# The four transposes of a tile's dispatched rows issued on float32r views

## Chip, cores, metric

One core of a Trainium2 chip. The metric is the device time of the whole kernel in microseconds, lower is better.

## What is computed

A layer on x of shape (4, 512, 512), float32: a layer norm, then the sum of x, an attention branch (convolution of three taps, q/k/v, 16 heads over blocks of 128 tokens, output projections) and a mixture of experts. The change is in the last:

```python
logits = xt @ gate_w.T                      # 2048 tokens, 8 experts
top_vals, top_idx = jax.lax.top_k(softmax(logits), 2)
h1 = jnp.einsum('th,efh->tef', xt, w1)      # h = 512, f = 800
h3 = jnp.einsum('th,efh->tef', xt, w3)
act = jax.nn.silu(h1) * h3
expert_out = jnp.einsum('tef,ehf->teh', act, w2)
y = jnp.einsum('te,teh->th', w_full, expert_out)
```

## The kernel before

Three stages run one after another. `front` normalises x, routes the tokens, scatters their rows by expert into the DRAM tensor `dispatched_rows`, and computes the first batch's attention. `experts_block` works through 39 tiles of 128 dispatched rows, tiles of one expert behind one another. `back` computes the attention of the other batches and adds the expert rows. Engines are synchronised by semaphores written out by hand, and each engine's order is the order of its program.

A float32 matrix product of the experts is made of three float32r matmuls (`three_passes`, lines 86 to 88): both operands are split into a high half, rounded to float32r, and a low half, the remainder. Weights come by SyncE's queue into `shared`; POOL (from the second expert on) makes `whi` (L1078) and `wlo` (L1085) of them, one expert ahead of TensorE, and waits for `y_done` of the last tile that uses the slot.

Per tile n TensorE's order is: `up` part 0 (24 matmuls of 384 columns, stationary `xTh` or `xTl`, moving `whi` or `wlo`), seven transposes of the previous tile's activations (L1190), `up` part 1 (24 matmuls of 416 columns), the four transposes of the rows of tile n + 1 (L1168, `transpose_rows(n + 2)`; each turns 128 x 128 of `xrow` and writes a quarter of the PSUM bank `tX`), and `down` of the previous tile (18 matmuls of 512 columns and one more, L1203). `transpose_rows` waits for `row_loaded`. Behind it ScalarE copies the bank into `xTh` (L1243) and only then issues the load of the next rows into `xrow` (L1239, ScalarE's queue), and VectorE writes `xTl` as the bank less `xTh` (L1319). In the call of a transpose the rows are the stationary operand, loaded by the PEld instruction, and `ident`, an identity matrix of 128 x 128, is the moving one. The profile names the moving operand first: `bank<-ident,xrow`.

`ident` is written once by POOL at the start (L732, L737) and is also used by the transposes of the front (L324, L783, L800), of the attention (L471) and of the activations (L1190).

Of the kernel before, what the change touches and what calls it, by code (L numbers as in the profile page):

```python
# [20 lines left out]
F32 = mybir.dt.float32  # L21
F32R = mybir.dt.float32r
I32 = mybir.dt.int32
U32 = mybir.dt.uint32
ALU = mybir.AluOpType
# [3 lines left out]
P = 128  # L29
BATCH, LEN, DM = 4, 512, 512  # L30
# [60 lines left out]
def aligned(at):  # L91

    return -(-at // 32) * 32
# [13 lines left out]
def build(nc, x, conv_w, columns, wq, wk, wv, bv, wo, proj_w, proj_b, gate, experts, out):  # L107
    xn_d = nc.dram_tensor("xn_rows", [TOK, DM], F32, kind="Internal").ap()
    xg_d = nc.dram_tensor("dispatched_rows", [SLOTS + NPAD * P, DM], F32, kind="Internal").ap()
    y_d = nc.dram_tensor("expert_rows", [SLOTS, DM], F32, kind="Internal").ap()  # L110
    base_d = nc.dram_tensor("first_attention", [LEN, DM], F32, kind="Internal").ap()
    ctx = ExitStack()
    with ctx:
        def keep(name, shape, dt=F32):
            return ctx.enter_context(nc.sbuf_tensor(name, shape, dt))


        t = dict(
            ident=keep("ident", [P, P]),
            slot=keep("slot", [P, TOPK, NT], I32),  # L120
            gates=keep("gates", [P, TOPK, NT]),
            tile_waits=keep("tile_waits", [1, EXPERT_TILES], I32),
            tile_slots=keep("tile_slots", [1, EXPERT_TILES], I32),
            released=keep("released", [1, NE + 1], I32),


            qkvh=keep("second_qkvh", [P, PROJ, LEN], F32R),
            qkvl=keep("second_qkvl", [P, PROJ, LEN], F32R),

            columns=keep("columns_s", [P, COLUMNS]),  # L130
            bvb=keep("bvb", [P, H * DH]),
            shared_at=aligned(nc.sbuf_base),

            shared=keep("shared", [P, 2, RAWW]),
        )


        t["first_raw"] = nc.alloc_sbuf_tensor_at("first_raw", [P, PIECE_AT[FIRST]], F32, offset=nc.sbuf_base)

        t["cw_at"] = aligned(nc.sbuf_base) + 4 * (2 * HP * LEN + HP * W + 2 * DM)  # L140
        t["pw_at"] = t["cw_at"] + 4 * (2 * TAPS * DC * NO + 2 * DC * LP + TPB * H * DH + HP * LEN)
        t["cw"] = nc.alloc_sbuf_tensor_at("last_cw", [P, 2, TAPS * DC, NO], F32R, offset=t["cw_at"])
        t["pw"] = nc.alloc_sbuf_tensor_at("last_pw", [P, PROJ, 2, H * DH], F32R, offset=t["pw_at"])
        for slot, at, size in ((1, t["cw_at"], 2 * TAPS * DC * NO), (3, t["pw_at"], 2 * PROJ * H * DH)):
            assert nc.sbuf_base + 4 * slot * WCOLS <= at and at + 4 * size <= nc.sbuf_base + 4 * (slot + 1) * WCOLS

        t["base_stored"] = [ctx.enter_context(nc.semaphore(f"base_stored{i}")) for i in range(2)]
        t["y_stored"] = ctx.enter_context(nc.semaphore("y_stored"))
        t["first_loaded"] = ctx.enter_context(nc.semaphore("first_loaded"))
        banks = [ctx.enter_context(nc.psum_tensor(f"bank{i}", [P, 512], F32)) for i in range(8)]  # L150
        weights = (conv_w, columns, wq, wk, wv, bv, wo, proj_w, proj_b)
        front(nc, t, banks, x, gate, weights, experts, xn_d, xg_d, base_d)
        experts_block(nc, t, banks, experts, (conv_w, wq, wk, wv), xg_d, y_d)
        back(nc, t, banks, x, weights, xn_d, y_d, base_d, out)

# [487 lines left out]
def front(nc, t, banks, x, gate, weights, experts, xn_d, xg_d, base_d):  # L643
# [5 lines left out]
    with ctx:  # L649
# [6 lines left out]
        ident, slot, gates = t["ident"], t["slot"], t["gates"]  # L656
# [24 lines left out]
        base = nc.alloc_sbuf_tensor_at("base", [P, 2, DM], F32, offset=A.vh_at)  # L681
# [47 lines left out]
        @block.gpsimd  # L729
        def _(pool):  # L730
            g = nc.gpsimd
            g.memset(ident[:], 0.0).then_inc(consts, 1)  # L732
            g.memset(less[:], 0.0).then_inc(consts, 1)
            g.memset(ones[:], 1.0).then_inc(consts, 1)
            g.memset(zrow[:], 0.0).then_inc(consts, 1)
            pool.wait_ge(consts, 2)
            g.affine_select(out=ident[:], in_=ident[:], compare_op=ALU.not_equal, fill=1.0, base=0,  # L737
                            pattern=[[-1, P]], channel_multiplier=1).then_inc(consts, 1)

            g.affine_select(out=less[:], in_=less[:], compare_op=ALU.is_ge, fill=1.0, base=0,  # L740
                            pattern=[[-1, P]], channel_multiplier=1).then_inc(consts, 1)
            ok = dict(allow_small_or_imprecise_dtypes=True)
            g.iota(lane[:], [[1, 1]], base=0, channel_multiplier=1, **ok).then_inc(consts, 1)
            g.iota(eno[:], [[1, NE]], base=-NE, channel_multiplier=0, **ok).then_inc(consts, 1)
            g.iota(dumps[:], [[P, NPAD]], base=DUMP, channel_multiplier=1, **ok).then_inc(consts, 1)
            g.iota(tails[:], [[P, SPARE]], base=0, channel_multiplier=1, **ok).then_inc(consts, 1)
            g.iota(tileno[:], [[1, EXPERT_TILES]], base=0, channel_multiplier=0, **ok).then_inc(consts, 1)
            A.constants(pool)
            for n in range(WSPLITS):
                A.lo_piece(g, n)  # L750

            pool.wait_ge(routed, 1)
            for j in range(NPAD):
                g.indirect_dma_start(xg_d[:, :], bass.IndirectOffsetOnAxis(ap=pads[:, j:j + 1].bitcast(U32), axis=0),
                                     zrow[:], None).then_inc(padded, 16)
            for i in range(NT):
                for k in range(TOPK):
                    g.indirect_dma_start(xg_d[:, :],
                                         bass.IndirectOffsetOnAxis(ap=slot[:, k, i:i + 1].bitcast(U32), axis=0),
                                         xb[:, i, :], None).then_inc(sent, 16)  # L760
            pool.wait_ge(padded, 16 * NPAD)
            pool.wait_ge(sent, 16 * TOPK * NT)
# [263 lines left out]
def experts_block(nc, t, banks, experts, attention_weights, xg_d, y_d):  # L1026
# [3 lines left out]
    with ctx:  # L1030
        def sb(name, shape, dt=F32):
            return ctx.enter_context(nc.sbuf_tensor(name, shape, dt))

        def sem(name):
            return ctx.enter_context(nc.semaphore(name))

        ident, tile_waits, tile_slots, released = t["ident"], t["tile_waits"], t["tile_slots"], t["released"]
# [1 line left out]


        whi, wlo = sb("whi", [P, 2 * WCOLS], F32R), sb("wlo", [P, 2 * WCOLS], F32R)
        xrow = sb("xrow", [P, DM])
        xTh, xTl = sb("xTh", [P, DC, P], F32R), sb("xTl", [P, DC, P], F32R)
        silu, act = sb("silu", [P, FF]), sb("act", [P, AC * P])

# [3 lines left out]
        hA1, hA3, hB1, hB3, tA, tB, tX, yP = banks  # L1049
# [4 lines left out]
        row_loaded = sem("row_loaded")  # L1054
# [107 lines left out]
        def _(pe):  # L1162
            mm = nc.tensor.matmul
            def transpose_rows(n):

                pe.wait_ge(row_loaded, n * 16)
                for c in range(DC):
                    last = nc.tensor.transpose(tX[:, c * P:(c + 1) * P], xrow[:, c * P:(c + 1) * P], ident[:])  # L1168
                last.then_inc(xT_done, 1)

            def up(n, part, base, at):
# [40 lines left out]
            def tile(n, before=True, after=True):  # L1212

                base, at = place(n)
                pe.wait_ge(xT_hi, n + 1)
                pe.wait_ge(xT_lo, n + 1)
                up(n, 0, base, at)
                if before:
                    transpose_act(n)
                up(n, 1, base, at)  # L1220
                if after:
                    transpose_rows(n + 2)
                if before:
                    down(n, *place(n - 1))

            transpose_rows(1)
            tile(0, before=False)
            tile(1)
# [7 lines left out]
        def _(a):  # L1236
            s = nc.scalar
            def load_rows(n):
                a.dma_start(xrow[:], xg_d[bass.ds(n * P, P), :]).then_inc(row_loaded, 16)  # L1239

            def hi_xT(n):
                a.wait_ge(xT_done, n)
# [24 lines left out]
            def tile(n, before=True, after=True, fetch=True):  # L1267
                gate_part(n, 0)
                if before:
                    hi_aT(n)  # L1270
                gate_part(n, 1)
                if after:
                    hi_xT(n + 2)
                    if fetch:
                        load_rows(n + 2)
                if before:
                    store_y(n)

            load_rows(0)
            a.wait_ge(t["first_loaded"], 16 * FIRST)  # L1280
            for i in range(FIRST):
# [283 lines left out]
```

## Time and profile before

| | |
|---|---|
| Median of 3 runs | 1002.66 us (999.02 to 1004.2) |
| Span of the profiled execution | 994.9 us |
| TensorE matmul busy (PE) | 924.4 us, 93% |
| TensorE weight load busy (PEld) | 805.9 us, 81% |
| GpSimd (POOL) | 488.0 us, 49% |
| VectorE (DVE) | 414.2 us, 42% |
| ScalarE (ACT) | 326.9 us, 33% |
| DMA, mean over the span | 112 GB/s |

The rows come from one profiled execution. Matmuls are pipelined and their records overlap, so that the distance between starts, not the recorded length, is what one of them takes. The timeline merges equal instructions: its second number is the time from the first one's start to the last one's end, and "x4" their count. PEld is the load of a stationary operand, which runs beside the matmul before it. L12 is line 12 of the kernel.

### The profile page before, as it was taken

The numbers are of one execution on the slowest core, as the hardware profiler recorded it, in microseconds if no ns is written. First come the engines' busy times: TensorE is split into PE (matmuls) and PEld (weight loads), VectorE is DVE, ScalarE is ACT, GpSimd is POOL, SyncE is SP. The second block draws the span as 40 slices with busy tenths as digits, with TensorE's granted clock in tenths as the row PEclk, the third lists the DMA queues.
The fourth block names the chain that finished last, engine by engine and source line by source line (L and its number), as shares of the span: only waits on it lengthen the run. The fifth ranks groups of instructions, "written<-read, shape, count | busy, mean of one in ns | idle before, by whom it ended". The sixth has DMA issues, their size and how long they took to land. (4 is left out here: it accounts for less than half of the span.)

```text
span 994.9 us, 17826 instructions
## 1 busy us (share of the span) xinstructions
PE 924.4 (93%) x5592; PEld 805.9 (81%) x5593; DVE 414.2 (42%) x740; ACT 326.9 (33%) x905; POOL 488.0 (49%) x347
## 2 busy tenths in 40 slices
PE   3699997899999999999999999999979899899877
PEld 2477775899999999999999999999967687677655
DVE  6835883512221222122222212221216864983793
ACT  4315662422221222122212222221215544552483
POOL 3505760570921912909309275450005775776675
PEclk9899999899999999999999999999999999999999
DMA  9303547351531521534314344231005025112311
GB/s 340 107 19 138 202 182 273 125 177 32 170 107 42 171 95 45 179 95 152 125 38 168 103 139 138 67 102 42 22 32 170 22 65 190 42 42 95 117 44 64
DMA packets 41824, 111.35 MB, mean 112 GB/s; under 512 B 4864, under 2 KB 9984, under 8 KB 41792
## 3 DMA queue, kind: packets, MB, share of 16 engines
q1 hardware_dynamic: 22128, 64.52, 19.1%
q0 software_dynamic: 7280, 23.86, 7.1%
q10 hardware_dynamic: 12384, 22.55, 6.9%
q8 instruction: 19, 0.31, 0.1%
q14 instruction: 13, 0.11, 0.0%
HBM read 81.03 MB, written 29.88 MB: 111 GB/s over the span
## 5 line engine op out<-in xcount | busy, mean ns | idle before, releaser
L86 PE MATMUL bank<-whi,xTh 128*128 x624 | 218.8, 351 | 3.5 <-DVE xTl L1319 3.5
L88 PE MATMUL bank<-whi,xTl 128*128 x624 | 215.5, 345 | 0.0
L87 PE MATMUL bank<-wlo,xTh 128*128 x624 | 215.0, 345 | 0.0
L1078 POOL CAST whi<-shared 128x1536 fp32r<-128x1536 f32 (+2 forms) x49 | 67.5, 1378 | 237.3 <-PE bank L1203 197.0
L1314 DVE TENSOR_TENSOR act<-silu,bank 128x384 f32<-128x384 f32 x78 | 43.0, 551 | 301.8 <-PE bank L1190 301.7
L1085 POOL TENSOR_TENSOR wlo<-shared,whi 128x1536 fp32r<-128x1536 f32 (+1 forms) x42 | 150.9, 3593 | 3.4
L1256 ACT ACTIVATE silu<-bank 128x384 f32<-128x384 f32 x78 | 39.4, 505 | 275.1 <-PE bank L88 275.1
L86 PEld LDWEIGHTS bank<-whi,xTh 128*128 128x128 f32 x624 | 118.2, 189 | 6.3 <-issue 4.2
L87 PEld LDWEIGHTS bank<-wlo,xTh 128*128 128x128 f32 x624 | 118.3, 190 | 2.5
L88 PEld LDWEIGHTS bank<-whi,xTl 128*128 128x128 f32 x624 | 117.8, 189 | 0.6
L86 PE MATMUL bank<-whi,aTh 128*128 x234 | 95.4, 408 | 3.0 <-DVE aTh L1329 3.0
L88 PE MATMUL bank<-whi,aTl 128*128 x234 | 92.5, 395 | 0.0
L87 PE MATMUL bank<-wlo,aTh 128*128 x234 | 92.3, 394 | 0.0
L512 ACT ACTIVATE b_s<-b_s,b_nmax 128x128 f32<-128x128 f32 x192 | 74.3, 389 | 25.2 <-DVE b_nmax L552 25.1
L1263 ACT ACTIVATE ysb<-bank 128x512 f32<-128x512 f32 x39 | 23.3, 598 | 155.1 <-PE bank L1203 155.1
L1435 POOL TENSOR_SCALAR ye<-ye,gate 128x512 f32<-128x512 f32 x32 | 52.1, 1634 | 25.4 <-DMA ye<-expert_rows,idx 25.4
L1311 DVE TENSOR_TENSOR act<-silu,bank 128x128 f32<-128x128 f32 x39 | 11.3, 289 | 108.1 <-ACT silu L1256 108.1
L86 PEld LDWEIGHTS bank<-whi,aTh 128*128 128x128 f32 x234 | 44.0, 188 | 11.8 <-issue 3.2
L88 PEld LDWEIGHTS bank<-whi,aTl 128*128 128x128 f32 x234 | 43.9, 188 | 10.3
L87 PEld LDWEIGHTS bank<-wlo,aTh 128*128 128x128 f32 x234 | 44.1, 188 | 9.0
L1426 POOL DMA_INDIRECT ye<-expert_rows,idx x32 | 35.3, 1102 | 18.1 <-POOL gate L1423 13.2
L305 POOL MEMSET b_mask<- 128x128 f32 x1 | 0.2, 204 | 83.9 <-POOLq L1030 83.9
(245 smaller groups left out, 1728.8 us busy)
## 6 DMA issues: line engine op xcount, KB each, us to landing
shared<-in_experts SPq DMA_DIRECT2D x28, 768.0 KB, 4.3
shared<-in_experts SPq DMA_DIRECT2D x14, 832.0 KB, 4.4
xrow<-dispatched_rows ACTq DMA_DIRECT2D x39, 256.0 KB, 2.7
expert_rows<-ysb ACTq DMA_DIRECT2D x39, 256.0 KB, 2.0
xb<-in_x SPq DMA_DIRECT2D x4, 1024.0 KB, 8.2
first_raw<-in_experts SPq DMA_DIRECT2D x4, 768.0 KB, 8.7
res<-in_x SPq DMA_DIRECT2D x12, 256.0 KB, 3.8
out<-res SPq DMA_DIRECT2D x12, 256.0 KB, 2.3
```

The source lines that it names most:

```text
L86: nc.tensor.matmul(out, hi, rhi, start=first, stop=False)
L87: nc.tensor.matmul(out, hi, rlo, start=False, stop=False)
L88: return nc.tensor.matmul(out, lo, rhi, start=False, stop=last)
L512: last = self.nc.scalar.activation(self.s[:, g % RINGS, j, :], self.s[:, g % RINGS, j, :], ACT.Exp, bias=self.nmax[:, g % RINGS, j:j + 1], ...
L1078: return eng.activation(dst, src, ACT.Copy) if eng is nc.scalar else eng.tensor_copy(dst, src)
L1085: return eng.tensor_tensor((wlo if i < NPC - 1 else whi)[rows, at], source(i, half, rows), whi[rows, at].bitcast(F32), ALU.subtract)
L1256: s.activation(silu[:, f0:f0 + f], (hA1, hB1)[part][:, 0:f], ACT.Silu).then_inc((siluA, siluB)[part], 1)
L1263: s.activation(ysb[:], yP[:], ACT.Copy).then_inc(y_copied, 1)
L1311: v.tensor_tensor(act[:, FF - FLAST:].rearrange("p (r c) -> p r c", c=FLAST), silu[:, FF - FLAST:FF].unsqueeze(1).to_broadcast(four), hB3[ ...
L1314: v.tensor_tensor(act[:, f0:f0 + f], silu[:, f0:f0 + f], (hA3, hB3)[part][:, 0:f], ALU.mult)\
L1426: g.indirect_dma_start(ye[:, k, :], None, y_d[:, :], bass.IndirectOffsetOnAxis(ap=idx[:, k:k + 1].bitcast(U32), axis=0))\
L1435: g.tensor_scalar(ye[:, k, :], ye[:, k, :], gate[:, k:k + 1], None, ALU.mult).then_inc(scaled, 1)
```

## The change

The identity is allocated as float32r under the name `identr`, and `ident` becomes a float32 view of the same memory, used by all other transposes. The affine select that writes the diagonal writes through the float32r tensor. The rows' buffer `xrow` is allocated as float32r, and its load is issued on a float32 view of it. The four transposes of L1168 take the float32r buffer, the float32r identity and a float32r view of the PSUM bank. The readers of the bank are as before.

```diff
-            ident=keep("ident", [P, P]),
+            identr=keep("ident", [P, P], F32R),
...
+        t["ident"] = t["identr"][:].bitcast(F32)
...
-            g.affine_select(out=ident[:], in_=ident[:], compare_op=ALU.not_equal, fill=1.0, base=0,
+            g.affine_select(out=t["identr"][:], in_=ident[:], compare_op=ALU.not_equal, fill=1.0, base=0,
                             pattern=[[-1, P]], channel_multiplier=1).then_inc(consts, 1)
...
-        xrow = sb("xrow", [P, DM])
+        xrow = sb("xrow", [P, DM], F32R)
...
                 for c in range(DC):
-                    last = nc.tensor.transpose(tX[:, c * P:(c + 1) * P], xrow[:, c * P:(c + 1) * P], ident[:])
+                    last = nc.tensor.transpose(tX[:, c * P:(c + 1) * P].bitcast(F32R), xrow[:, c * P:(c + 1) * P],
+                                               t["identr"][:])
                 last.then_inc(xT_done, 1)
...
-                a.dma_start(xrow[:], xg_d[bass.ds(n * P, P), :]).then_inc(row_loaded, 16)
+                a.dma_start(xrow[:].bitcast(F32), xg_d[bass.ds(n * P, P), :]).then_inc(row_loaded, 16)
```

## Rows read from the trace of the kernel before

**Rows 1.** the page: busy time; and the granted clock of PE in 40 slices.

```profile
PE 924.4 (93%) x5592; PEld 805.9 (81%) x5593; DVE 414.2 (42%) x740; ACT 326.9 (33%) x905; POOL 488.0 (49%) x347
...
PEclk9899999899999999999999999999999999999999
```

**Rows 2.** busy time by windows: 400 to 700 us; then sum and mean of five tiles.

```profile
core 0: us, PE busy (x) PEld busy (x) DVE busy (x) ACT busy (x) POOL busy (x), PEclk, DMA share, GB/s
...
400.00:700.00 300.00, 300.00 (x1632) 279.10 (x1631) 67.59 (x147) 65.22 (x126) 145.15 (x65) 1.00 0.33 109
...
sum 71.65, PE 71.65 PEld 66.75 DVE 16.10 ACT 15.53 POOL 40.73; mean PE 14.33 PEld 13.35 DVE 3.22 ACT 3.11 POOL 8.15
```

**Rows 3.** who waited for whom, 170 to 720 us: us in total, times, longest us.

```profile
DVE act L1314 <- PE bank L1190: 293.7, 37, 8.0
...
POOL whi L1078 <- PE bank L1203: 197.0, 6, 39.3
...
PE bank L1168 <- DMA xrow<-dispatched_rows: 5.4, 1, 5.4
...
PE bank L86 <- DVE xTl L1319: 3.5, 2, 1.8
```

**Rows 4.** timeline of PE: start us, length us, line, out<-in, count.

```profile
400.03 0.35 PE L88 MATMUL bank<-whi,xTl 128*128 x1
400.22 0.60 PE L1168 MATMUL bank<-ident,xrow 128*128 128x128 f32 x4
400.58 0.47 PE L86 MATMUL bank<-whi,aTh 128*128 x1
400.89 0.39 PE L87 MATMUL bank<-wlo,aTh 128*128 x1
401.12 0.40 PE L88 MATMUL bank<-whi,aTl 128*128 x1
```

**Rows 5.** the same stretch on PEld.

```profile
400.04 0.55 PEld L1168 LDWEIGHTS bank<-ident,xrow 128*128 128x128 f32 x4
400.55 0.19 PEld L86 LDWEIGHTS bank<-whi,aTh 128*128 128x128 f32 x1
```

**Rows 6.** groups by form, whole span: count | busy us, mean ns | idle before.

```profile
L496 PE MATMUL bank<-b_pT,b_vh 128*64 128x128 f32 x384 | 27.7, 289 | 13.5 <-DVE b_pT L574 13.5
L618 PE MATMUL bank<-b_oT,b_wo_s 128*128 128x128 f32 x192 | 23.9, 278 | 0.0
...
L625 PE MATMUL bank<-b_pj_s,b_att 128*128 128x512 f32 x24 | 11.9, 618 | 2.0 <-ACT b_att L639 2.0
...
L86 PEld LDWEIGHTS bank<-whi,xTh 128*128 128x128 f32 x624 | 118.2, 189 | 6.3 <-issue 4.2
...
L618 PEld LDWEIGHTS bank<-b_oT,b_wo_s 128*128 128x128 f32 x192 | 22.9, 194 | 1.9 <-issue 1.9
...
L496 PEld LDWEIGHTS bank<-b_pT,b_vh 128*64 128x64 f32 x384 | 21.6, 142 | 20.6 <-DVE b_pT L574 16.4 <-issue 3.9
```

**Rows 7.** timeline of PE at the end: float32 products.

```profile
981.78 1.09 PE L496 MATMUL bank<-b_pT,b_vh 128*64 128x128 f32 x16
...
985.53 2.84 PE L625 MATMUL bank<-b_pj_s,b_att 128*128 128x512 f32 x6 [0.67 <-ACT b_att L639]
988.21 1.95 PE L618 MATMUL bank<-b_oT,b_wo_s 128*128 128x128 f32 x16
```

**Rows 8.** timeline of PE, the first group, at the low clock.

```profile
173.28 1.12 PE L1168 MATMUL bank<-ident,xrow 128*128 128x128 f32 x4 [5.44 <-DMA xrow<-dispatched_rows]
```

**Rows 9.** tile xrow, whole span: count, min/median/max ns, first and last start.

```profile
L1168 PEld LDWEIGHTS bank<-ident,xrow x156: 137/139/231, 173.3 to 716.4; 128*128 128x128 f32 x156
L1168 PE MATMUL bank<-ident,xrow x156: 270/272/478, 173.3 to 716.5; 128*128 128x128 f32 x156
...
DMA to landing us min/median/max: 2.5/2.7/3.9
```

**Rows 10.** the write of ident on POOL, in the same columns.

```profile
L737 POOL TENSOR_SCALAR_AFFINE_SELECT ident<-ident x1: 282/282/282, 2.0 to 2.0; 128x128 f32<-128x128 f32 x1
```

## Prediction

> **What bounds the kernel now.** I began with the page's line of engines and its slices: TensorE is busy 93% of the span, far ahead of POOL's 49%, and its granted clock is 9 tenths or more in every slice but one [rows 1]. The table by windows says the same in microseconds: from 400 to 700 us PE is busy 300 of 300 us, clock 1.00, that is the upper of its two levels, 2.4 GHz, with VectorE and ScalarE below a quarter and POOL just under half [rows 2]. The waits of that stage are the third view: PE waits for another party three times in all, 5.4 us for the first rows and 3.5 us in two waits for the first low halves; everyone else waits for PE, 294 us in the longest entry [rows 3]. So whatever the four transposes cost on PE is on the path, and each nanosecond cut between two PE instructions moves the end of the stage. The order of work inside one tile is in two strips of the timeline, PE and PEld [rows 4, 5].
>
> **What a transpose costs now.** There are 156 of them, 39 groups of four, with a median recorded length of 272 ns [rows 9]. That length is not the price: records overlap. Four transposes take 0.60 us from first start to last end [rows 4], so the starts stand (600 - 272) / 3 = 109 ns apart; I call it 110. The fifth step, from the last transpose to the first matmul behind it, follows from the rows behind it: L87 starts at 400.89, its neighbours 0.23 us apart, so L86 took the array at about 400.66, again 0.11 us after the last transpose (400.55). The first of the four starts 0.19 us after L88, which is L88's own length on the array. So a group holds the array 4 x 110 = 440 ns, 39 groups hold it 17 us. That is 1.7% of the span, and nothing here can win more than a part of it.
>
> What are those 110 ns made of? In the one group at the low clock (the first, at 173.28) the same four need 1.12 us with the longest record 478 ns [rows 8, 9]: (1.12 - 0.478) / 3 = 214 ns, twice 110 within 3%. So the gap is array time, and at 2.4 GHz it is about 256 cycles for 128 moving columns, two a column. The float32 products of 512 columns show the same two: six in 2.84 us with about 0.62 us each, (2.84 - 0.62) / 5 = 0.44 us a gap, against 0.23 us for a float32r matmul of 512 columns [rows 4, 6, 7]. That is 0.45 ns a column; the float32r matmul of 416 columns at 400.03 takes 0.19 us, 0.46 ns a column [rows 4].
>
> **The change, part by part.**
> The identity becomes a float32r tensor, written by one affine select on POOL, 282 ns, once [rows 10]. As float32 or float32r output of 128 columns it is the same instruction; even doubled it is 0.3 us at 2 us into the span, ahead of any PE work. Zero.
> The rows' buffer becomes float32r and its load is issued on a float32 view: same bytes, same queue, same 39 transfers of 2.7 us [rows 9]. No wait, no semaphore and no order changes. Nothing is moved past anything. Zero.
> The other transposes (the 273 of the activations, those of the front and of the attention) keep float32 views. Zero.
> What is left is the type of 156 transposes, of both operands and of the PSUM output. The profile of before has no float32r transpose at all, so the price has to be bounded.
>
> The moving side: if one pass over the identity is enough, as for every float32r matmul here, 128 columns take 128 x 0.455 = 58 ns.
> The stationary side: the load of the rows. A float32 transpose's load is recorded at 139 ns, a float32r matmul's (L86) at 189 and a float32 matmul's (L618) at 194 [rows 6, 9]. So float32r as such makes no load shorter or longer; transposing does, by 50 ns. I therefore expect 139 again. What gap does a load of 139 allow? The loads of 194 ns allow a gap of 111 ns in a stream of products ((1.95 - 0.278) / 15) [rows 6, 7], so one that is 50 to 55 ns shorter should allow about 60. A load of 142 ns does go through at 54 ns a piece: sixteen products of L496 in 1.09 us, (1.09 - 0.289) / 15 = 53 ns, though those alternate between two halves of the array [rows 6, 7]. The bound from above is that nothing gets shorter, 110 ns; below nothing (a loss) is treated with the rivals. Between 58 and 110 I take 60 ns, the nearest rows being the float32r rate and the 139 ns load.
>
> Three gaps of a group lie between two transposes: 3 x (110 - 60) = 150 ns. The fourth, into L86, is not shortened: L86's load (0.19 us) starts with the last transpose [rows 5] and hands over 0.11 us later, which is what a load of that length needs by the row of L618; it is due next when the transpose is no longer late. If that gap too is freed, 50 ns more a tile, 2.0 us in all. The sum: 39 x 150 ns = 5.9 us. A group's last record also ends sooner, but ScalarE's copy of the rows and VectorE's subtraction have a whole half tile ahead of their reader, except for the first two tiles where PE stands 1.8 us for them; there the gain is passed on, not lost.
>
> Does it arrive? POOL splits the weights and waits 197 us for PE at expert changes [rows 3], so it would be late only if PE were earlier by far more than 0.15 us a tile. The stage ends 5.9 us earlier, and the last stage, whose program each engine starts behind the expert stage's, moves with it. Clock: PE had 1.00 through the stage and stays without a gap [rows 2]. So 994.9 becomes 989.0 us of span. The executions shown have a median of 1002.66, 7.8 us over this span; the same offset gives 996.8 us.
>
> Two rules to weigh. First the trace: the loads in float32r and in float32 matmuls are recorded at 189 and 194 ns [rows 6], as good as the same. The Trainium skill (TensorE: Matmul & The Clock Gate, Weight-path perf modes) says that a fast weight load is on for 128 weights of any type but FP32. If float32r counted as such a type, L86's load would be a short one and hold nobody up, the fourth gap would be freed as well, and the sum would be 4 x 50 x 39 = 7.8 us, 994.9; the two nearly equal rows speak against it, and I stay with three gaps. Second: a transpose is recorded at 272 ns. The same page (Part 4, PE-mode transpose) gives about 275 ns in a kernel and says that the latency of reading SBUF, 173 ns, is most of it. The length agrees with the trace; if that latency set the pace, fewer passes would bring nothing and the time were rival (b)'s, 1002.7. The rows show 110 ns from start to start, doubled at the low clock, so here the latency lies under the neighbours, and this only keeps (b)'s chance from being smaller.
>
> **The rivals.**
> (a) Half the step. A load's recorded length has a part that follows the clock: 231 ns at the low clock against 139 at the high one [rows 9], so 92 ns of it are cycles. If the next transpose can start only when those are through, the gap becomes 92 ns, the saving 18 x 3 x 39 = 2.1 us, time 1000.6. An own float32r transpose rate between one and two cycles a column ends in the same place: 80 ns a gap gives 3.5 us, 999.2. For it: that a single-pass gap has to be under 61 ns rests on a stream whose own limit I can't separate (load or product). Against: the loads of 194 ns go through 111 ns apart, so 83 ns of such a record lie under its neighbour, and 139 less 83 is 56.
> (b) Nothing. The view changes the type's name, the array moves 32-bit words in the same two passes, or the float32r load in transpose mode takes the 189 ns of a matmul's and holds the 110 ns gap by itself. Time 1002.7. For it: transposes only pass bits through, and two cycles a column may be what 32 bits need, whatever they are called. Against: the rate of two a column is shared with the float32 products, which are split.
> (c) Slower: a float32r operand of only 128 moving columns is run as float32 products are, two instructions of 110 ns each instead of one. The float32r matmuls of this kernel have 384 to 512 columns (the two kinds of [rows 4] have 416 and 512), so nothing excludes a penalty for short ones. The count speaks: in the last stage L618 has 192 instructions [rows 6] for 3 batches x 4 x 8 = 96 calls in the source. Then each transpose takes 222 ns instead of 110, 112 x 156 = 17.5 us more, 1020.1. It would decide from the first tile, since PE has no slack to hide it in. A smaller version, a longer load alone (189 and not overlapped), would add up to 50 x 156 = 7.8 us, 1010.5.
>
> **How the numbers follow.** Forecast (gap 55 to 65 ns, 994.9 with the fourth gap, 996.8 without): 0.42. Rival (a): 0.26. Rival (b): 0.23. Rival (c): 0.09. The predicted time is the forecast's, 996.8. For 8 in 10 the range takes in (a) and (b) and the spread of the executions shown, some 2 us to each side: 993 to 1004.5. A measurement of this kernel tells about 0.5% from no change, that is 5 us. Faster by more: most of the forecast (5.9 us is only just over) and a small part of (a), 0.39. Slower by more: (c), 0.09. Within: 0.52. The forecast's own range is 993 to 999.
>
> **What would show it.** In the profile after, the group of L1168 in the timeline: four in about 0.22 + 3 x 0.06 = 0.40 us if right, 0.46 to 0.50 in (a), 0.60 in (b), eight instructions or over 0.9 us in (c). The load's record: 139 ns if right, 189 in one form of (b). L86 behind them 0.11 us after the last transpose. A whole tile, from one group of L1168 to the next, 14.33 us before on the average of five windows [rows 2], becomes 14.18. PE still busy throughout 400 to 690. I am wrong if the gap is not near 60 ns, or if the tile does not shorten by three gaps.

## The result, and the profile after

| | before | after |
|---|---|---|
| median | 999.39 us (20 runs) | 994.83 us (20 runs) |
| ratio | | 0.9957, 95% interval 0.9944 to 0.9971 |
| span of the profiled execution | 994.9 us | 992.4 us |
| one tile, steady stretch | 14.360 us | 14.273 us |

The kernel is faster by 4.6 us between the medians, 0.43% by the ratio, clear of no change by its interval (2.9 to 5.6 us) and yet inside the half per cent that the prediction had called no change. With more runs the median of before itself came down from 1002.66 to 999.39. The two profiled executions differ by 2.5 us.

The page of the changed kernel has the same bound, in the lines that answer to [rows 1]:

```profile
PE 921.0 (93%) x5592; PEld 803.0 (81%) x5593; DVE 414.7 (42%) x740; ACT 325.7 (33%) x905; POOL 488.3 (49%) x347
...
PEclk9899999899999999999999999999999999999999
```

The clock's row is as before, to the digit. (It has an 8 in two slices, not in one as the prediction says of [rows 1]; both are before the steady stretch.) The waits of PE from 170 to 720 us answer to [rows 3]:

```profile
PE bank L1169 <- DMA xrow<-dispatched_rows: 5.6, 1, 5.6
PE bank L86 <- POOL wlo L1086: 2.0, 1, 2.0
PE bank L86 <- DVE xTl L1321: 1.7, 1, 1.7
```

No wait more than before. The 2.0 us by POOL's `wlo` stands where one of VectorE's two waits for the low halves stood. What changed is inside the group. The timeline of PE and then of PEld around a group in the middle of the stage, against [rows 4] and [rows 5] (start us, length us, instruction; L1169 is what L1168 was):

```profile
398.77 0.35 PE L88 MATMUL bank<-whi,xTl 128*128 x1
398.96 0.46 PE L1169 MATMUL bank<-ident,xrow 128*128 128x128 f32 x4
399.25 0.47 PE L86 MATMUL bank<-whi,aTh 128*128 x1
399.56 0.39 PE L87 MATMUL bank<-wlo,aTh 128*128 x1
```

```profile
398.77 0.50 PEld L1169 LDWEIGHTS bank<-ident,xrow 128*128 128x128 f32 x4
399.22 0.19 PEld L86 LDWEIGHTS bank<-whi,aTh 128*128 128x128 f32 x1
399.33 0.19 PEld L87 LDWEIGHTS bank<-wlo,aTh 128*128 128x128 f32 x1
```

Four transposes end after 0.46 us instead of 0.60. But the next matmul does not follow as before: L87 starts at 399.56, and with the 0.23 us that one matmul of 512 columns takes, as in the prediction, L86 took the array at 399.33. With a last record of 0.25 us the fourth transpose started at 398.96 + 0.46 - 0.25 = 399.17, and L86 came 0.16 us behind it, not 0.11. From the first transpose to L86 it is 0.37 us, 0.44 before. The row of PEld says why. Four loads take 0.50 us with the last one 0.14 us long, so their starts span 0.36 us. The first step is 0.19 us, since the second load starts only when the first transpose takes the array (398.77 to 398.96). The other two are (0.36 - 0.19) / 2 = 0.085 us each, where [rows 5] give (0.55 - 0.14 - 0.19) / 2 = 0.11. L86's load follows at the same pace, and 0.11 us ahead of L87's. All transposes of the stage, against [rows 9] (count, then minimum, median and maximum in ns):

```profile
L1169 PEld LDWEIGHTS bank<-ident,xrow x156: 138/141/182, 173.4 to 713.1; 128*128 128x128 f32 x156
L1169 PE MATMUL bank<-ident,xrow x156: 223/246/367, 173.4 to 713.2; 128*128 128x128 f32 x156
...
DMA to landing us min/median/max: 2.5/2.7/4.0
```

The load's record is unchanged (141 against 139 ns), the transpose's is shorter (246 against 272). The length of a tile comes from groups 33 tiles apart. First the kernel before:

```profile
242.26 0.60 PE L1168 MATMUL bank<-ident,xrow 128*128 128x128 f32 x4
...
716.14 0.60 PE L1168 MATMUL bank<-ident,xrow 128*128 128x128 f32 x4
```

and then the kernel after:

```profile
241.95 0.46 PE L1169 MATMUL bank<-ident,xrow 128*128 128x128 f32 x4
...
712.97 0.46 PE L1169 MATMUL bank<-ident,xrow 128*128 128x128 f32 x4
```

(716.14 - 242.26) / 33 = 14.360 and (712.97 - 241.95) / 33 = 14.273 us: 87 ns a tile, 3.4 us for 39 tiles. The forecast was 150 ns a tile. Not all of the 87 ns is the group's. From the first transpose to L87, the second matmul behind it, it is 0.67 us before [rows 4] and 0.60 after; averaged over 34 tiles it is 62 ns less, 21 for each of the three gaps and 2.4 us in 39 tiles. The other 25 ns come in the `down` matmuls behind it. The changed kernel with plain products in place of its transposes (e5 below), whose group is as long as before, has 22 ns less in that stretch too and 26 ns more in the next `up`, so they are not a price of the transposes; what moves them is not shown.

### The profile page after: what moved, and what is told of

Read it like the earlier page. It is cut to its first block and busy times, and to the rows that moved or that the text cites. A ratio compares the mean times of both kernels' runs of the same rounds, so it can differ in the third digit from the quotient of the medians.

```text
span 992.4 us, 17826 instructions
## 1 busy us (share of the span) xinstructions
PE 921.0 (93%) x5592; PEld 803.0 (81%) x5593; DVE 414.7 (42%) x740; ACT 325.7 (33%) x905; POOL 488.3 (49%) x347
## 5 line engine op out<-in xcount | busy, mean ns | idle before, releaser
L86 PE MATMUL bank<-whi,xTh 128*128 x624 | 218.7, 351 | 3.7 <-POOL wlo L1086 2.0
L88 PE MATMUL bank<-whi,xTl 128*128 x624 | 215.4, 345 | 0.0
L87 PE MATMUL bank<-wlo,xTh 128*128 x624 | 214.8, 344 | 0.0
L86 PEld LDWEIGHTS bank<-whi,xTh 128*128 128x128 f32 x624 | 118.2, 189 | 6.2 <-issue 4.0
L87 PEld LDWEIGHTS bank<-wlo,xTh 128*128 128x128 f32 x624 | 118.4, 190 | 2.2
L88 PEld LDWEIGHTS bank<-whi,xTl 128*128 128x128 f32 x624 | 117.8, 189 | 0.7
L86 PE MATMUL bank<-whi,aTh 128*128 x234 | 94.9, 406 | 3.0 <-DVE aTh L1331 3.0
L88 PE MATMUL bank<-whi,aTl 128*128 x234 | 92.4, 395 | 0.0
L87 PE MATMUL bank<-wlo,aTh 128*128 x234 | 92.3, 395 | 0.0
L86 PEld LDWEIGHTS bank<-whi,aTh 128*128 128x128 f32 x234 | 44.0, 188 | 11.8 <-issue 3.2
L88 PEld LDWEIGHTS bank<-whi,aTl 128*128 128x128 f32 x234 | 44.1, 189 | 10.3
L87 PEld LDWEIGHTS bank<-wlo,aTh 128*128 128x128 f32 x234 | 44.0, 188 | 8.6
L497 PE MATMUL bank<-b_pT,b_vh 128*64 128x128 f32 x384 | 27.5, 288 | 15.0 <-DVE b_pT L575 14.9
```

The costliest lines, as they stand in the source:

```text
L86: nc.tensor.matmul(out, hi, rhi, start=first, stop=False)
L87: nc.tensor.matmul(out, hi, rlo, start=False, stop=False)
L88: return nc.tensor.matmul(out, lo, rhi, start=False, stop=last)
L497: last = nc.tensor.matmul(banks[6][rows, h // 2 * P:(h // 2 + 1) * P], self.vh[:, blk, at:at + DH], self.pT[:, j, :], start=True, stop=True)
```

## The experiments

Two questions were open: what a float32r transpose really costs, and what holds it at that. In most kernels below eight more transposes stand behind the four of a group, so that their distance can be read in a stream. They write values that are already there once more, so nothing is left out. The gap is worked out as in the prediction: the merged length less the recorded length of one, divided by the steps between. This counts from the first record's start, so it comes out too long where the first record is longer than the others, because it starts early and waits (e4, e10); there the first one is left off.

**e1. A long stream of float32.**

```diff
-                for c in range(DC):
+                for c in list(range(DC)) * 3:
                     last = nc.tensor.transpose(tX[:, c * P:(c + 1) * P], xrow[:, c * P:(c + 1) * P], ident[:])
```

> The kernel before with each group of four float32 transposes issued three times over (12 instead of 4, the same result written again). It measures what one float32 transpose costs in a long stream. Both theories: 8 more at 110 ns are 880 ns a tile, 34.3 us in 39 tiles, the group some 0.27 + 11 x 0.11 = 1.48 us long.

1031.4 us, 1.0325 of before (1.0291 to 1.0359). Two groups in its timeline, 35 tiles apart:

```profile
216.18 1.47 PE L1168 MATMUL bank<-ident,xrow 128*128 128x128 f32 x12
...
749.35 1.47 PE L1168 MATMUL bank<-ident,xrow 128*128 128x128 f32 x12
```

(1.47 - 0.272) / 11 = 109 ns. By the tiles: (749.35 - 216.18) / 35 = 15.233 us instead of 14.360, and 873 / 8 = 109 ns for each added one. The price that the prediction read off a group of four holds.

**e2. A long stream of float32r.** The same edit on the changed kernel.

> The changed kernel with each group issued three times over (12 instead of 4). Theory A: a float32r transpose costs about 83 ns wherever it stands, so 8 more are 660 ns a tile, 26 us in 39 tiles. Theory B: in a stream the gap is the 60 ns of the prediction and the rest of the missing gain is lost at the two edges of a group (the step from and to float32r matmuls): 480 ns a tile, 18.7 us. Against the triple group of float32 theory A expects 8.3 us less on top of the 3 us of the plain change, theory B 15.6 us less on top of it.

1023.6 us, 1.0253 of before (1.0209 to 1.0297). Two groups, 35 tiles apart, with a median record of 0.249 us:

```profile
217.85 1.15 PE L1169 MATMUL bank<-ident,xrow 128*128 128x128 f32 x12
...
741.22 1.15 PE L1169 MATMUL bank<-ident,xrow 128*128 128x128 f32 x12
```

(1.15 - 0.249) / 11 = 82 ns, an average that takes in two short steps at the front: the first two of a group are 58 and 69 ns in the trace, the others 81 to 88. By the tiles: (741.22 - 217.85) / 35 = 14.953 us instead of 14.273, 680 / 8 = 85 ns for each added one. Theory A holds, with 85 ns: a stream of float32r transposes does not run at 60. (The medians of e1 and e2 lie 7.8 us apart, where theory A expected 11.3; the tiles give 280 ns, 10.9 us, and the four runs of e2 spread over 6 us.)

**e3 and e7. Half the moving columns, half the load, in float32r.** Behind the four of a group, eight more of one shape:

```diff
+                for h in range(2):
+                    for c in range(DC):
+                        # e3: 64 moving, 128 loaded columns
+                        last = nc.tensor.transpose(tX[:, c * P:c * P + 64].bitcast(F32R), xrow[0:64, c * P:(c + 1) * P],
+                                                   t["identr"][0:64, 0:64])
+                        # e7: 128 moving, 64 loaded columns
+                        last = nc.tensor.transpose(tX[0:64, c * P:(c + 1) * P].bitcast(F32R), xrow[:, c * P:c * P + 64],
+                                                   t["identr"][:])
```

(each kernel has one of the two calls; the comments are put in here). The identity is as wide as the rows are many, so that half the moving columns comes with rows 0 to 63 alone.

> The changed kernel, each group followed by 8 float32r transposes with 64 moving columns and 128 loaded ones (rows 0 to 63 only, the same values written again). If the load and its hand-over pace a float32r transpose, each extra one still costs about 83 ns: 26 us, as in the triple group. If the moving columns pace it (1.5 cycles a column), each costs about 40 to 60 ns: 12 to 19 us.

> The changed kernel, each group followed by 8 float32r transposes with 128 moving columns and only 64 loaded ones (the first 64 columns of each chunk, the same values written again). If the load paces, each costs 83 less 27, about 57 ns: 17.8 us. If the moving columns pace at 1.5 cycles a column, each costs the same as a whole one, about 80 ns: 25 us.

The eight of e3 in one group, and all of them:

```profile
218.08 0.46 PE L1169 MATMUL bank<-ident,xrow 128*128 128x128 f32 x4
218.47 0.84 PE L1173 MATMUL bank<-ident,xrow 64*128 64x64 f32 x8
```

```profile
L1173 PEld LDWEIGHTS bank<-ident,xrow x312: 134/136/179, 175.3 to 749.7; 64*128 64x128 f32 x156
L1173 PE MATMUL bank<-ident,xrow x312: 246/247/312, 175.3 to 749.7; 64*128 64x64 f32 x156
```

(0.84 - 0.247) / 7 = 85 ns: half the moving columns, and the gap has not shrunk. The eight of e7:

```profile
215.91 0.46 PE L1169 MATMUL bank<-ident,xrow 128*128 128x128 f32 x4
216.20 0.65 PE L1173 MATMUL bank<-ident,xrow 128*64 128x128 f32 x8
```

```profile
L1173 PEld LDWEIGHTS bank<-ident,xrow x312: 108/111/162, 174.0 to 735.5; 128*64 128x64 f32 x156
L1173 PE MATMUL bank<-ident,xrow x312: 218/223/308, 174.0 to 735.5; 128*64 128x128 f32 x156
```

(0.65 - 0.223) / 7 = 61 ns: half the load, and the gap falls by over a quarter, to near the 58 ns of one pass over 128 columns. So a float32r transpose of 128 x 128 is paced by loading its stationary operand, not by a rate of its own for the moving one. As whole kernels, in single runs, e7 took 1013.9 us (about 19 more than the changed kernel, 17.8 expected) and e3 1031.9 us (37 more, 26 expected). e3's surplus is at both seams: 0.39 us from the first of the four to the first of the eight (e7: 0.29), where a transpose of 64 rows follows one of 128, and again from the last of the eight to L86, as much more. The gap in the stream, not the sum, is the reading here.

**e4 and e8. The same two shapes in float32**, on the kernel before.

> The kernel before, each float32 group followed by 8 float32 transposes with 64 moving columns and 128 loaded ones (rows 0 to 63, the same values written again). Load theory: in float32 too a load and its hand-over need about 83 ns and were hidden under the two passes (110 ns); with the moving columns halved to 53 ns the load comes out and the gap is about 83 ns. Rival (the load of float32 costs 55 ns or less, and float32r made it dearer): the gap is 55 to 60 ns.

> The kernel before, each float32 group followed by 8 float32 transposes with 128 moving columns and 64 loaded ones. Load theory: float32 is paced by its two passes over the moving columns, so halving the load changes nothing, gap 107 to 110 ns. Rival (the load paces float32 too): 80 ns or less.

1034.3 and 1030.5 us, single runs. The eight of e4 in one group,

```profile
217.64 0.71 PE L1171 MATMUL bank<-ident,xrow 64*128 64x64 f32 x8
```

the same without the first, and the eight loads:

```profile
217.75 0.60 PE L1171 MATMUL bank<-ident,xrow 64*128 64x64 f32 x7
```

```profile
217.64 0.57 PEld L1171 LDWEIGHTS bank<-ident,xrow 64*128 64x128 f32 x8 [0.17 <-issue]
```

```profile
L1171 PEld LDWEIGHTS bank<-ident,xrow x312: 134/139/221, 174.5 to 750.8; 64*128 64x128 f32 x156
L1171 PE MATMUL bank<-ident,xrow x312: 221/223/366, 174.5 to 750.8; 64*128 64x64 f32 x156
```

and of e8:

```profile
218.52 1.04 PE L1171 MATMUL bank<-ident,xrow 128*64 128x128 f32 x8
```

```profile
L1171 PE MATMUL bank<-ident,xrow x312: 272/273/421, 175.6 to 752.2; 128*64 128x128 f32 x156
```

e8: (1.04 - 0.273) / 7 = 110 ns. Float32 is paced by its two passes over the moving columns; half the load changes nothing.

e4: the whole row would give (0.71 - 0.223) / 7 = 70 ns, but its first transpose, behind one of 128 rows, is recorded 0.11 us ahead of the second and is longer than the rest. Without it the gap is (0.60 - 0.223) / 6 = 63 ns, and the loads give (0.57 - 0.139) / 7 = 62. The single steps of the steady tiles are 61 to 63. So a float32 load of 128 columns lets the next transpose follow after 62 ns, where the same shape in float32r (e3) needs 85, with a load recorded at 136 ns against 139. That is not the 83 of the load theory but nearly the 55 to 60 of the rival: float32r made this load dearer. The first group, at the low clock (0.50 of full), says the same. Here are the eight of e4 and then of e3:

```profile
174.54 1.11 PE L1171 MATMUL bank<-ident,xrow 64*128 64x64 f32 x8
```

```profile
175.34 1.20 PE L1173 MATMUL bank<-ident,xrow 64*128 64x64 f32 x8
```

The first records are 0.366 and 0.312 us long, so the gaps are 106 ns in float32, which is two passes over 64 columns at this clock (half of the 214 in the prediction), and 127 in float32r.

**e9 and e10. Both halved.** To see what the load costs a column, and whether the two types stay apart (the expectation of e10 takes the 70 ns of e4's whole row for its gap). The line is e10's, the loops around it as in e3; e9 has the float32r views.

```diff
+                        last = nc.tensor.transpose(tX[0:64, c * P:c * P + 64], xrow[0:64, c * P:c * P + 64], ident[0:64, 0:64])
```

> The changed kernel, each group followed by 8 float32r transposes of 64 x 64 (64 loaded and 64 moving columns, the same values written again). So far float32r gaps are 82 ns with 128 loaded columns whatever moves, and 61 with 64 loaded and 128 moving, where the moving columns alone need 58. If 61 was the moving columns' limit and the load costs one column a cycle on top of a fixed 29 ns, this gap is about 56 ns; if 61 was the load's, it stays 61.

> The kernel before, each group followed by 8 float32 transposes of 64 x 64. With 128 loaded and 64 moving columns float32 had gaps of 70 ns where float32r had 85. If the type itself costs float32r some 15 ns at each change of the stationary operand, this gap is 15 ns below that of the float32r twin but not below the 53 ns of two passes over 64 columns: 53 to 55 ns. If the difference grew with the columns loaded, the two are less than 8 ns apart.

1022.2 and 1026.0 us, single runs. The eight of e9 and of e10:

```profile
216.77 0.60 PE L1173 MATMUL bank<-ident,xrow 64*64 64x64 f32 x8
```

```profile
L1173 PEld LDWEIGHTS bank<-ident,xrow x312: 105/107/126, 173.9 to 739.6; 64*64 64x64 f32 x156
L1173 PE MATMUL bank<-ident,xrow x312: 216/218/259, 174.0 to 739.6; 64*64 64x64 f32 x156
```

```profile
215.81 0.63 PE L1171 MATMUL bank<-ident,xrow 64*64 64x64 f32 x8
```

again without the first:

```profile
215.89 0.55 PE L1171 MATMUL bank<-ident,xrow 64*64 64x64 f32 x7
```

```profile
L1171 PE MATMUL bank<-ident,xrow x312: 216/216/313, 173.4 to 744.7; 64*64 64x64 f32 x156
```

float32r (0.60 - 0.218) / 7 = 55 ns, float32 (0.55 - 0.216) / 6 = 56 ns. The first is the expected 56: the 61 ns of e7 were the moving columns' limit. So with 64 loaded columns the float32r gap is 55, with 128 it is 85. If it grows evenly, that is 0.47 ns a column, about what a moving column takes, on top of 25 ns that do not depend on the columns; two sizes can't show that it does. The second result decides nothing between the types: two passes over 64 columns take 55 ns by themselves (half of 110), so a shorter float32 load would lie under them.

| loaded x moving columns | float32 | float32r |
|---|---|---|
| 128 x 128 | 109 ns | 85 ns |
| 128 x 64 | 62 ns | 85 ns |
| 64 x 128 | 110 ns | 61 ns |
| 64 x 64 | 56 ns | 55 ns |

**e5. A plain float32r product of 128 columns.**

```diff
-                    last = nc.tensor.transpose(tX[:, c * P:(c + 1) * P].bitcast(F32R), xrow[:, c * P:(c + 1) * P],
-                                               t["identr"][:])
+                    last = nc.tensor.matmul(tX[:, c * P:(c + 1) * P], xrow[:, c * P:(c + 1) * P], t["identr"][:],
+                                            start=True, stop=True)
```

> The changed kernel with the four transposes as plain float32r matmuls against the identity (no transpose mode; the rows are cut to float32r, so their low halves are lost). It measures a float32r product of only 128 columns. Load theory: the load is the 189 ns record of a matmul, which allows a gap of 110 ns, so a group is as long as before, and the span is that of the kernel before, about 995 us. The penalty for short float32r operands of rival (c) would show as 4 records twice as far apart, 220 ns, and some 17 us more.

999.2 us in a single run, span 997.6. One group and the L87 behind it, and the loads of all:

```profile
215.27 0.56 PE L1169 MATMUL bank<-ident,xrow 128*128 128x128 f32 x4
...
215.94 0.39 PE L87 MATMUL bank<-wlo,aTh 128*128 x1
```

```profile
L1169 PEld LDWEIGHTS bank<-ident,xrow x156: 187/190/333, 174.4 to 718.6; 128*128 128x128 f32 x156
```

From the first to L86 (215.94 - 0.23 = 215.71) it is 0.44 us, exactly the float32 transposes' 0.44. A float32r operand of 128 moving columns pays no double instruction. That the 110 ns are its load, recorded at 190 ns, and not a slow rate of 128 moving columns, is argued: no run halved either here, but L86's load of 0.19 us has the same 0.11 us to itself in every kernel. The transpose mode, whose load is recorded at 141 ns, is what makes the float32r view worth anything.

**e6. The activations as well.** The seven transposes of L1190 in float32r.

```diff
-        silu, act = sb("silu", [P, FF]), sb("act", [P, AC * P])
+        silu, act = sb("silu", [P, FF]), sb("act", [P, AC * P], F32R)
...
-                    last = nc.tensor.transpose(bank[:, o:o + P], act[:, c * P:(c + 1) * P], ident[:])
+                    last = nc.tensor.transpose(bank[:, o:o + P].bitcast(F32R), act[:, c * P:(c + 1) * P],
+                                               t["identr"][:])
```

> The changed kernel, and the seven transposes of the activations float32r as well (the buffer act is written as float32r, so its low halves are lost; the work is all issued). Load theory: six gaps of 110 become 83, 162 ns a tile, 6.3 us in 39 tiles on top of the changed kernel, and the seventh into L86 stays: about 0.989 of the kernel before. At the 60 ns of the prediction it would be 11.7 us, 0.984.

991.2 us, 0.9917 of before (0.9896 to 0.9939). A group of seven with L86 and L87 behind it, and then the same group with float32 views in kernel e5:

```profile
209.76 0.71 PE L1192 MATMUL bank<-ident,act 128*128 128x128 f32 x7
210.31 0.42 PE L86 MATMUL bank<-whi,xTh 128*128 x1
210.58 0.35 PE L87 MATMUL bank<-wlo,xTh 128*128 x1
```

```profile
209.95 0.93 PE L1192 MATMUL bank<-ident,act 128*128 128x128 f32 x7
...
210.90 0.35 PE L87 MATMUL bank<-wlo,xTh 128*128 x1
```

0.82 us from the first transpose to L87 instead of 0.95: 130 ns, where 162 were expected. The groups of L1169 in this kernel, 33 tiles apart:

```profile
243.22 0.46 PE L1169 MATMUL bank<-ident,xrow 128*128 128x128 f32 x4
...
709.95 0.46 PE L1169 MATMUL bank<-ident,xrow 128*128 128x128 f32 x4
```

(709.95 - 243.22) / 33 = 14.143 us a tile, 130 ns less than the changed kernel, so 5.1 us in 39 tiles. Six gaps of 22 ns less are again fewer than the 27 each of the expectation, the first steps being short and the last one into L86 longer. The median shows 3.6 us less than that of the changed kernel, compatible with it given an interval of some 2 us to either side. It is the fastest of the kernels, at the price of the low halves of the activations.

## Why the prediction came out as it did

**Where the time is.** Right. PE bounded the stage, each change of PE's steps went to the end of it: an added float32 transpose, 109 ns from the next in the stream, made a tile 109 ns longer, and a float32r one, 81 to 88 ns from the next, made it 85 longer.

**The price before.** Right: 110 ns was forecast from one group, 109 measured in a stream, 110 with half the load. That it is two passes over the moving columns is shown by e8 (half the load, no change), by e10 (half of both, 56 ns) and by the first group of e4 (half the moving columns, 106 ns for 214 at the low clock).

**The gap after, 60 ns.** This is the step that failed; 85 ns was measured. The moving side was right, 58 ns forecast and not more than 61 measured (e7). The load's side failed, and at one sentence: from matmul loads recorded at 189 and 194 ns it concluded that float32r as such makes no load shorter or longer, expected 139 ns again and gave such a load a gap of about 60. The record did stay (141 ns). For a float32 transpose 60 is nearly right too: e4 has 62 with 128 loaded columns (of 64 rows). But the same shape in float32r (e3) goes at 85. So it was the type that the prediction put at nothing, and it costs 23 ns a gap that no record of a load shows. The starting point, 111 ns for a load of 194, could as well have been the two passes of a float32 product; e5 has a single pass, with 110 ns again. The other support, the stream at 53 ns (L496), loads 64 columns, in float32, and alternates between halves of the array, as the prediction itself had noted; it could not speak for 128 columns of float32r.

**The step into L86.** Forecast to stay at 0.11 us. In the records it is 0.16 us, the transposes before it being only about 70 ns apart (60, 62 and 86 in the trace, the first two near the forecast); the two errors belong together, since it is the loads that are evenly spaced, at 0.085 us, and the first one is still made under L88. What counts is the whole from the first transpose to L86: 0.44 before, 0.37 after, 0.29 forecast. That the seam gives no gain of its own was right in effect.

**The sum.** 5.9 us forecast, 3.4 us by the steady tiles, 4.6 us by the medians (2.9 to 5.6). Taken from the present median of before the forecast would be 993.5 us, and 994.8 were measured. That 996.8 came within 2.0 us of it is in part luck. The 7.8 us between the median of the three runs and the span were taken for an offset, but in every run on record the time is only 1.5 to 1.7 us above the span of the same run. The rest was spread between executions: the profiled one was quick, and the median of the three timed ones stood 3.3 us above that of twenty. The gain, forecast too large, made up for part of it. Nor does the place in the range speak for the gap of 60 ns: 993 to 1004.5 us takes in the 999.4 of the kernel before as well, and a gain of 3.4 us by the tiles is rival (a)'s (2.1 to 3.5), not the forecast's.

**The zeros.** The identity written as float32r, the load of the rows on a float32 view (2.7 us to landing as before), the untouched transposes: nothing of them shows.

**The rivals.** (a) had the right party, the next transpose held by the load of its operand, and its two prices, 92 and 80 ns a gap, enclose the 85 measured; its 0.46 us for a group of four is what the timeline has. Its working of the 92 is not borne out: the load's record grows from 139 to 231 ns at the low clock in float32, where the load is not the limit, but only from 141 to 182 in float32r, where it is. Its second reading, a rate of one and a half cycles for each moving column, gives 80 ns and is refuted by e3 and e7. (b) is excluded by the gap. (c) was the one on the slow side: e5 has short float32r operands without a second instruction. The Trainium skill (TensorE: Matmul & The Clock Gate, Weight-path perf modes) has a fast weight load for 128 weights of any type but FP32. No run here shows one in float32r: L86's load is 0.19 us as before and still needs its 0.11 us, and the transpose's load, 85 ns against 62, is the slower in float32r. The same page of the Trainium skill (Part 4, PE-mode transpose) says that the latency of reading SBUF is most of a transpose's time. It has no hold on the pace here: a record of 246 ns and 85 ns from one to the next.

**What stays open.** Why a float32r transpose needs 85 ns for 128 loaded columns where float32 needs at most 62. A fixed cost of the type is not excluded, since at 64 loaded columns the two passes hide it. Nor is it shown that the float32 load would keep its 62 ns with all 128 rows, as e4 loads 64 of them; in float32r the rows made no difference (e2 and e3, both 85). And no run says what the 25 ns beside the columns are.

## What to carry to other kernels

A transpose on TensorE is a load of the data and a pass of the identity, and in a stream the longer of the two sets the pace: in float32 the two passes (110 ns for 128 columns), in float32r the load (85 ns). When one limit is lifted, size the next from the distance of starts in a stream of the same shape and the same type: loads with records of nearly the same length (136 and 139 ns) went at 85 and 62 ns. And look at the first record of a merged row before dividing; if it waits, the gap comes out too long (70 ns for 62). The gain is per step between two transposes, not per transpose, so it needs them in groups and PE as the bound.

## What was not expected of the hardware

- The load of a float32r transpose allows a gap of 85 ns for 128 columns, with 64 or 128 moving, and of 55 for 64. In float32 one of 128 columns allows 62 (e4, 64 rows).
- A plain float32r matmul of 128 x 128 is no faster than a float32 transpose, 110 ns each, most likely because its load alone needs that; with the transpose mode on the same operands it is 85.
- At the low clock (0.50 of full) the first group of four took 0.75 us instead of 1.12 [rows 8], a larger gain than at the high one:

```profile
173.44 0.75 PE L1169 MATMUL bank<-ident,xrow 128*128 128x128 f32 x4 [5.56 <-DMA xrow<-dispatched_rows]
```
